# Edge records loaded into the gather's own buffer, with the node rows added by the gather's transfers

## The edit

The records' 100 words go straight into `rows`, whose rows grow from 97 to 101 words: four of indices, 96 of values, one of ones. A slot's load waits until the matmuls of the slot's previous group are done. Each gather adds its node rows to words 4 to 99 in the transfer. VectorE reads the target places from `rows` and only takes the maximum with zero. The buffer `rec_in` and its semaphores go; other users of its memory get one of their own.

```diff
-        rows = sb("rows", [P, SLOTS, GT, RS])
+        rows = sb("rows", [P, SLOTS, GT, RW + 1])
...
             def load_records(G, g):
-                sp.wait_ge(rec_free, G + 1)
-                sp.dma_start(rec_in[:, g, :, :].rearrange("p t w -> p (t w)"),
-                             rec_dst_rows[:, bass.ds(G * (GT * RW), GT * RW)]).then_inc(rec_arrived[g], 16)
+                sp.wait_ge(rows_free, G * GT + GT)
+                sp.dma_start(rows[:, g, :, 0:RW].bitcast(I32),
+                             rec_tiles[:, bass.ds(G * GT, GT), :]).then_inc(rec_arrived[g], 16)
+            sp.wait_ge(sums_zero, 1)
             for g in range(SLOTS):
                 load_records(g, g)
...
                     pool.wait_ge(rec_arrived[g], 16 * (it + 1))
-                    pool.wait_ge(rows_free, (it * SLOTS + g + 1) * GT)
                     begin()
-                    gather(g, table, lambda g, j: rec_in[:, g, j, 0:1])
+                    for j in range(GT):
+                        pool.indirect_dma_start(out=rows[:, g, j, 4:RW], out_offset=None, in_=table,
+                                                in_offset=at(ap=rows[:, g, j, 0:1].bitcast(I32), axis=0),
+                                                compute_op=ALU.add).then_inc(gathered[g], 16)
...
-                    nc.tensor.matmul(psum[:, bass.ds(at[j], RS)], onehot[:, g % 2, j * P:(j + 1) * P], rows[:, g, j, :],
+                    nc.tensor.matmul(psum[:, bass.ds(at[j], RS)], onehot[:, g % 2, j * P:(j + 1) * P], rows[:, g, j, 4:RW + 1],
...
-            V.memset(rows[:, :, :, D:RS], 1.0).then_inc(sums_zero, 1)
+            V.memset(rows[:, :, :, RW:RW + 1], 1.0).then_inc(sums_zero, 1)
...
             def add_messages(it, g):
                 dve.wait_ge(rec_arrived[g], it * 16 + 16)
-                make_onehot(g, it * SLOTS + g, rec_in[:, g, :, 2].bitcast(F32))
+                make_onehot(g, it * SLOTS + g, rows[:, g, :, 2])
                 dve.wait_ge(gathered[g], it * (16 * GT) + 16 * GT)
-                m = rows[:, g, :, 0:D]
-                V.tensor_tensor(m, m, rec_in[:, g, :, 4:RW].bitcast(F32), ALU.add).then_inc(pre_ready, 1)
-                dve.wait_ge(pre_ready, it * SLOTS + g + 1)
+                m = rows[:, g, :, 4:RW]
                 V.tensor_scalar(m, m, 0.0, None, ALU.max).then_inc(msg_ready, 1)
...
-            def records_read(G):
-                dve.wait_ge(onehot_ready, G + 1)
-                dve.sem_inc(rec_free, 1)
```

More of the change, by code:

```diff
@@ L200, in build @@
         idx_st = sb("staged_rows", [P, SLOTS, GT], I32)
-        rec_in = sb("records_in", [P, SLOTS, GT, RW], I32)
-        rec_flat = rec_in[:, :, :, :].rearrange("p s t w -> p (s t w)").bitcast(F32)
+        ZW = RW * T // ZEROS
+        rec_flat = sb("records_in", [P, RING_S * MC * ED + ZW + SG * P // 2])
         ea_in = rec_flat[:, 0:RING_S * MC * ED].rearrange("p (s w) -> p s w", s=RING_S)
-        ZW = RW * T // ZEROS
         zeros = rec_flat[:, RING_S * MC * ED:RING_S * MC * ED + ZW]
         block_rows = halves(rec_flat, RING_S * MC * ED + ZW, SG * P)
-        assert ZW * ZEROS == RW * T and ZW >= ECP and RING_S * MC * ED + ZW + SG * P // 2 <= SLOTS * GT * RW
+        assert ZW * ZEROS == RW * T and ZW >= ECP
         STAGE = 4736
@@ L450, in build @@
         rec_arrived = [sem(f"rec_arrived{i}") for i in range(SLOTS)]
-        rec_free = sem("rec_free")
         gathered = [sem(f"gathered{i}") for i in range(SLOTS)]
@@ L454, in build @@
         rows_free = sem("rows_free")
-        pre_ready = sem("pre_ready")
         msg_ready = sem("msg_ready")
@@ L886, in _ @@
             nc.scalar.copy(stage[0:ER, RING_S - 1, 0, 3:4].bitcast(F32), sloc[0:ER, EC:ECP]).then_inc(last_staged, 1)
-            act.sem_inc(rec_free, SLOTS)
             act.wait_ge(ends_known, 1)
@@ L1736, in _ @@
                     add_messages(it, g)
-                    records_read(it * SLOTS + g)
                     add_sums(it * SLOTS + g)
@@ L1741, in _ @@
                 add_messages(LAG - 1, g)
-                records_read(G)
                 if g < SLOTS - 1:
```

## The computation

```python
msg = jax.nn.relu(x[src] + edge_attr @ We + be)
aggr = jax.ops.segment_sum(msg, dst, num_segments=x.shape[0])
h = x + aggr
```

## Baseline

| | before |
|---|---|
| median of 3 runs | 7876.99 us (7872.27 to 7893.08) |
| the profiled execution's own time | 7895.71 us |
| its span | 7894.0 us |
| PE busy, share of the span | 5494.8 us, 70% |
| DVE busy | 2695.7 us, 34% |
| ACT busy | 1559.4 us, 20% |
| POOL busy | 3337.0 us, 42% |
| gathers of the first layer, first and last start | 1187.8 and 2729.2 us |
| PE, DVE, POOL busy of 1500 to 1700 us | 132.45, 168.97, 127.56 us |
| PE, DVE, POOL busy of 2300 to 2500 us | 113.35, 138.93, 99.75 us |

### Profiler output for the unedited kernel

The page is one execution under the profiler, slowest core; times in us unless marked ns, Lnnn a source line. Parts: engine busy times, 40 slices in busy tenths (PEclk is TensorE's granted clock), DMA queues, the critical chain, the costliest instruction groups (busy, mean ns, idle before and its releaser), DMA issues.

```text
span 7894.0 us, 136965 instructions
## 1 busy us (share of the span) xinstructions
PE 5494.8 (70%) x45326; PEld 4537.5 (57%) x45327; DVE 2695.7 (34%) x5954; ACT 1559.4 (20%) x3420; POOL 3337.0 (42%) x3295
## 2 busy tenths in 40 slices
PE   5776643666655568955555565555539999999998
PEld 3444422333333348944444444444439999999998
DVE  5100014888766632143333333333341111111112
ACT  2322210134555420021111121111100000000000
POOL 1777776665554400017777727777730000000000
PEclk7655555777778768986666676676659999999999
DMA  7212117223322323522323352232236666666665
GB/s 267 64 60 66 60 59 74 74 82 87 87 82 83 68 86 125 189 109 79 79 71 79 79 128 71 79 79 72 74 74 199 199 198 198 199 199 199 199 198 161
DMA packets 531454, 914.61 MB, mean 116 GB/s; under 512 B 223435, under 2 KB 365788, under 8 KB 530220
## 3 DMA queue, kind: packets, MB, share of 16 engines
q1 hardware_dynamic: 285688, 621.27, 25.0%
q0 software_dynamic: 104896, 162.89, 9.4%
q10 hardware_dynamic: 140646, 128.06, 5.3%
HBM read 705.38 MB, written 205.67 MB: 115 GB/s over the span
## 4 chain that ended last, share of the span: by engine, by line
PE 42%; POOL 30%; issue 15%; DVE 6%; DVEq 4%; DMA 1%; SPq 1%; ACT 1%; ACTq 0%; POOLq 0%
PE bank L1344 30%; POOL rows L732 21%; POOL rec_dst L717 9%; PE bank L1227 6%; DVEq L514 3%; PE bank L1323 2%; PE bank L1216 1%; SPq L596 1%; DVE own_term L1725 1%; DVEq L1723 1%; PE bank L1289 1%; DVE onehot L1519 1%; DVE own_term L1723 0%; DVE rows L1705 0%; PE bank L1251 0%
## 5 line engine op out<-in xcount | busy, mean ns | idle before, releaser
L732 POOL DMA_INDIRECT rows<-relation_table,staged_rows x1664 | 1663.1, 999 | 1415.2 <-DMA staged_rows<-table_rows_of_tiles 908.7
L1298 PE MATMUL bank<-rows,onehot 128*128 128x96 f32 x3328 | 751.7, 418 | 1013.4 <-DMA rows<-relation_table,staged_rows 965.1
L1344 PE MATMUL bank<-own_term,h_transposed 128*128 128x192 f16 x16464 | 1378.1, 247 | 86.0 <-DMA h_transposed<-edge_counts_T 44.6
L1344 PEld LDWEIGHTS bank<-own_term,h_transposed 128*128 128x128 fp8e4 x16464 | 1364.7, 98 | 87.3 <-issue 86.5
L1298 PEld LDWEIGHTS bank<-rows,onehot 128*128 128x128 f32 x3328 | 702.7, 321 | 1066.6 <-issue 972.9
L732 POOL DMA_INDIRECT rows<-node_table,records_in x832 | 881.4, 1059 | 666.3 <-PE bank L1216 392.6
L1344 PE MATMUL bank<-own_term,staged_records 128*128 128x192 f16 x12348 | 1032.5, 246 | 0.0
L1344 PEld LDWEIGHTS bank<-own_term,staged_records 128*128 128x128 fp8e4 x12348 | 1020.0, 98 | 0.0
L717 POOL DMA_INDIRECT rec_dst<-staged_records,staged_record_rows x781 | 786.4, 1007 | 388.9 <-issue 388.9
L1777 DVE TENSOR_TENSOR edge_sums<-edge_sums,bank 128x96 f32 x1664 | 422.0, 254 | 1449.5 <-PE bank L1298 1240.7
L1227 PE MATMUL bank<-staged_records 128*128 128x448 f16 x1152 | 424.3, 552 | 489.9 <-DVE own_term L1725 332.9
(11 more groups left out here) (316 smaller groups left out, 5232.6 us busy)
## 6 DMA issues: line engine op xcount, KB each, us to landing
h_transposed<-edge_counts SPq DMA_DIRECT2D x280, 784.0 KB, 4.1
staged_records<-edge_counts SPq DMA_DIRECT2D x210, 784.0 KB, 4.1
h_transposed<-edge_counts_T SPq DMA_DIRECT2D x56, 784.0 KB, 4.2
rec_dst<-records_in SPq DMA_DIRECT2D x80, 520.0 KB, 13.1
records_in<-rec_dst SPq DMA_DIRECT2D x104, 400.0 KB, 3.2
edge_counts_T<-staged_records ACTq DMA_DIRECT2D x343, 112.0 KB, 1.7
staged_records<-edge_counts_T ACTq DMA_DIRECT2D x49, 784.0 KB, 5.6
edge_counts<-staged_records ACTq DMA_DIRECT2D x49, 784.0 KB, 7.3
```

The source lines that it names most:

```text
L732: pool.indirect_dma_start(out=rows[:, g, j, 0:D], out_offset=None, in_=source, in_offset=at(ap=index(g, j), axis=0)).then_inc(gathered[g], 16)
L1298: nc.tensor.matmul(tile_sum(g, j), onehot[:, g % 2, j * P:(j + 1) * P], rows[:, g, j, 0:D], start=True, stop=True).then_inc(rows_free, 1)
L1344: last = nc.tensor.matmul(banks[j][:, 0:2 * D], slots[c][:, at:at + P], z[:, c * SB + i, :], start=(c == 0 and i == 0), stop=(c == SG - 1 ...
```

## On the chip

The edit cost 1.2% of the run time.

The changed kernel takes 7979.57 us at the median of its 7 runs (7973.08 to 7997.96), against 7888.99 us at the median of 8 runs of the kernel before on the same chip (7872.27 to 7897.24). The ratio on record is 1.0124, with a 95% interval of 1.0109 to 1.0139: slower by about 98 us.

The account below looks back on a forecast made before the run. PE was taken to pace layer 0's edge stage at about 15.0 us per group. Minus 5 to 10 us for VectorE's add, plus 2 to 5 for later loads, gave about 5 us faster: 7872 us, range 7825 to 7915.

Parts of the forecast that it names:

- the gather was costed at the plain one's price: Edge stage of layer 0, GpSimd: eight gathers per group take about 10.8 us with gaps, so later record loads are covered.
- the lead of four slots: Edge stage: with four slots, gathered rows lie some 20 us before VectorE needs them, so a later gather is mostly covered.
- the strongest way to slower: GpSimd in the edge stage: adding gathers at 1.9 us, 17.6 us per eight, lose about 270 us; slower by over 0.3%: 0.20.
- PE's 15.0 us per group as the pace to hold against: Edge stage of layer 0: PE sets the pace of all 104 groups, about 15.0 us each.
- VectorE's add was worth little: VectorE in the edge stage: removing its 0.95 us add per group, 99 us in all, gains only 5 to 10 us.
- loading the records later costs next to nothing: Edge stage: loads after the slot's matmuls delay gathers by one landing, estimated 4 to 7 us; total cost 2 to 5 us.
- the lead of some 20 us: Edge stage: with four slots, gathered rows lie ready some 20 us before VectorE needs them.
- PE's gap ahead of its pair matmuls: PE, each group between message and pair matmuls: 4.52 to 5.73 us, taken as PE's own loading of 26 register values.

## Review

### Why the prediction was wrong

It forecast 7872 us, no change that matters, within 7825 to 7915; the kernel takes 7979.57 us, 1.24% more.

**The main cause.** A gather that adds keeps GpSimd busy for 1607 ns at the mean where the plain one took 1059 ns, and GpSimd issues eight per group, 0.30 us apart: 15.3 us a group against 10.9. With that GpSimd sets the pace for the first half of the stage, which runs at 13.8 us a group or less without it. With the adding form alone put into the old kernel the time rose by 1.53% (1.31 to 1.75), to 8006.95 us; with the new layout, the late load and plain gathers it was 0.02% off the old time (minus 0.13 to plus 0.08), 7874.39 us.

**The step that failed: the gather was costed at the plain one's price.** The prediction's sum took "about 10.8 us with gaps" for eight gathers and so found the delay covered by the lead of four slots. The adding form's price stood in no row of the trace before. A dearer adding form was named as the strongest way to slower, at 1.9 us each and 8145 us, and slower by over 0.3% got a chance of 0.20. The real price is 1.61 us. It shows in the shortest instruction as well, 938 ns plain and 1533 ns adding, so it is the instruction's own work and not only waiting. The packets point the same way: GpSimd's DMA queue moved the same 162.89 MB in 104896 packets before and in 198080 after. That is 93184 more over 832 gathers, 112 each, where its instructions had had 104896 / 3277 = 32 each. With half of the gathers adding, there are 151488, again 112 more for each of 416. The sizes of the packets in the traces say what they are: a plain gather moves its 128 rows in 16 packets of 3072 B, eight rows each, and an adding one in 128 packets of 384 B, one a row; 16 packets of 4 B come with either. That a packet a row is what takes the 0.6 us was not tested apart.

**A second step was too coarse: PE's 15.0 us per group as the pace to hold against.** The prediction's way to price a dearer gather was its excess over 15.0 us, times 104 groups. With the real price that gives (15.3 - 15.0) x 104 = 31 us, a third of what was measured. The stage has no one pace. In the first nine groups GpSimd itself set it, at 10.5 us a group from the fifth to the ninth, and a dearer gather costs there at once: the 9th group's sum came 27.5 us later. From the 9th to the 55th group the old kernel went at 13.8 us, and 15.3 cost another 66 us. Behind it the groups take 16.4 us in both kernels, and nothing is lost or won back: 94.7 us in all. With only every second gather adding, 13.1 us a group by the same count, the stage lost 11.2 us by its 9th group and nothing behind it (8.5 us at the 55th, 10 us at the last).

**Right: VectorE's add was worth little.** The prediction allowed 5 to 10 us for its 99 us. The chain of waits of the kernel before passed through the add for 4.3% of the time from 1300 to 1900 us, some 26 us, but little hung on it. With it taken out of the old kernel alone, the time was 7870.97 us against 7880.81, ratio 0.9988 (0.9975 to 1.0001), and VectorE's wait for the message matmuls grew from 158.9 to 340.2 us over the same stretch.

**Right: loading the records later costs next to nothing.** The prediction put it at 2 to 5 us. The load landed in 3.5 us, below the 4 to 7 us estimated. With plain gathers behind it and no add on VectorE, GpSimd waited for it in 90 cases, 468.6 us in all, and the kernel took 7874.39 us; the one with early loads and otherwise the same work took 7870.97 us, 3.4 us less, which is within the noise.

**Bound to fail with the first step: the lead of some 20 us.** The prediction counted on gathered rows lying ready that long before VectorE needs them. That holds as long as GpSimd is faster than the group. Once it is slower, four slots only postpone the moment when the lead is used up. After that VectorE waits 3.6 us at the mean for the rows, 240.5 us in 66 cases.

**Left open: PE's gap ahead of its pair matmuls.** The prediction put the 4.5 to 5.7 us down to PE's own loading of values, against the releaser that the row names. With VectorE's add taken out the gap kept a mean of 4.8 us (453.7 us in 94 cases, before 332.5 in 70). That does not decide it: the add stands ahead of the message matmuls, and one-hots that VectorE makes behind them would follow them at the same distance with or without it. Neither the loading nor the one-hots behind the message matmuls were varied.

The Trainium skill, "DMA: Bandwidth & Descriptors", section "SWDGE vs HWDGE vs iDMA", says that for a DMA issued from GpSimd a core there "runs C++ to compute the descriptor bytes", and that accumulating in a transfer is tied to that path. This agrees with the traces in that the price of adding appeared as busy time of GpSimd's instruction, 1607 against 1059 ns.

### What to carry to other kernels

Work that is folded into a transfer issued by GpSimd is paid on GpSimd: look up what the new form of the instruction costs before using the old form's mean, and where no row has it, take it as the main uncertainty rather than as a rival. Hold the busy time of the engine that gets the work, gaps included, against the pace of each part of the stage, not against the mean, and look at its start first: an engine that waits a lot later on can be the one that sets the pace there. To see where a loss arises, compare the same group in both traces and not the same microseconds. And ask first what the removed work was worth; here an engine that stood waiting was relieved of 99 us, for 10 us at most.

### What the runs showed of the hardware

An indirect gather of 128 rows of 384 B that adds into on-chip memory takes GpSimd 1.53 us at the least, a plain one 0.94 us, wherever the indices and the destination lie: the medians were 1543 ns in the new layout and 1547 ns in the old. Between two gathers there are 0.30 us, adding or not.

VectorE's add of two on-chip operands also lengthened GpSimd's gathers. Without it the plain gathers fell from 1059 to 1010 ns at the mean (840.3 us for 832 against 881.4), with the same shortest time of 938 ns. Adding ones took 1640 ns beside it and 1607 ns without it, though the layout differed there too. One gather of the kernel before in full, beside the one-hots' making, the add and the maximum:

```profile
1559.08 1.22 DVE L1696 TENSOR_TENSOR onehot<-places,records_in 128x1024 f32<-128x1024 f32 x1
1559.42 2.56 POOL L732 DMA_INDIRECT rows<-node_table,records_in  x1 [0.31 <-issue]
...
1560.21 0.95 DVE L1705 TENSOR_TENSOR rows<-rows,records_in 128x768 f32<-128x768 f32 x1
...
1561.20 0.56 DVE L1707 TENSOR_SCALAR rows<-rows 128x768 f32<-128x768 f32 x1
```

Over the whole trace, by what VectorE was doing when a gather began: with VectorE idle it took 0.94 us; in the add 0.52 us more at the mean (14 gathers), in the making of the group's one-hots, also from two on-chip operands, 0.40 us more (89), in the maximum, with one operand, 0.22 us more (62), and in the sum of a group, one of whose operands lies in PE's banks, nothing more (68). The Trainium skill, "SBUF — State Buffer", section "SBUF: two separate sides", tells of a port pair that VectorE and GpSimd share by an exclusive lock, taken among others by VectorE operations "with two SBUF inputs" against GpSimd ones that read this memory. The traces agree in that gathers were longer beside the add and the one-hots, which have two such inputs, and not beside the sum, which has one; the maximum, with one, lengthened them too. 41.1 us of gather time went with the add; which port held the gathers up, no run here shows.

Strided loads in runs of 400 B instead of 3200 B cost little: 1024 runs for the same 400 KB landed in 3.5 us at the median, against 3.2 us for 128.
